# A fused two-layer graph network: the last node steps rotate over four PSUM banks and keep their residual sums in PSUM

## The chip, the cores and the metric

The kernel runs on one core of one Trainium2 chip. The metric is the device time of one execution in microseconds. The kernel before was timed three times: median 1397.04 us (1396.63 to 1398.41). All data are float32 but for a few constants.

## The reference

```python
edge_index = stack([src, dst])
x = _layernorm(x + L0(x, edge_index, edge_attr_16))   # messages, segment sum by dst, update MLP, layer norm
x = _layernorm(x + L1(x, src, dst))                   # two SAGE convolutions, mean over incoming edges
# L1: h = relu(x @ W_self1 + agg(x) @ W_neigh1 + b1); h @ W_self2 + agg(h) @ W_neigh2 + b2
```

There are 100,000 nodes of 64 features and 25,000 edges sorted by `dst`. A node without an incoming edge has an aggregate of zero, so its whole row depends only on itself; the kernel computes every node that way ("dense" or node steps) and computes the nodes that end an edge separately ("edge" chunks). The rows of the second kind are then written over those of the first.

## The kernel before

**Node steps.** There are 98 steps s of 1024 nodes, each a tile of 128 partitions x 512 values (8 rows of 64 per partition). The `f_` operations are layer L0 with its two norms; they leave the new row in the SBUF tile `f_x1`. The `g_` operations are layer L1 of the same step, all in one PSUM bank `bank_g(s)`: TensorE transposes `f_x1` into the bank (`g_in`), ScalarE copies it out (`g_xT_`), TensorE multiplies (`g_hp`), ScalarE applies relu (`g_relu`), TensorE multiplies into the bank again (`g_o`). Then VectorE adds the residual, bank + `f_x1`, into the SBUF tile `g_r` (`g_sum`); ScalarE squares `g_r` (`g_sq_`); VectorE reduces (`g_var_`), ScalarE takes the root (`g_root`), VectorE the reciprocal into `g_rstd` (`g_rec`); VectorE multiplies `g_r` by `g_rstd` into the SBUF tile `g_out` (`g_scale`); the SyncE queue stores `g_out` to the output in HBM (`store_o`).

**Edge chunks.** There are 49 chunks of 512 edges, in three passes spread over the node steps: stage 1 (messages and L0), stage 2 (first convolution), stage 3 (second convolution). GpSimd issues their indirect gathers. The finished edge rows stay in SBUF, in `held`.

**Order of the work.** The five instruction streams are written out by hand, as lists of calls for an iteration m (`stage1`, `stage2`, `stage3`, `rest`). From m = 72 on (`rest`) there are node steps only. `G_WIDE` is 65: steps up to 64 use the single bank `psG`, and steps 65 to 97, 33 of them, use `psM[2]` and `psG` in turn. The banks `psM[0]` and `psM[1]` serve stage 3 and then lie idle.

**The scatter.** When its gathers are through, GpSimd issues the scatter of the edge rows: 49 chunks x 4 indirect DMAs of 128 rows (L684), `held` to the output, with the row numbers in the SBUF tile `edges`. A chunk overwrites rows that node steps have stored, so it must wait until those have landed (`dense_landed`, on `out_stored`): because `dst` is sorted, chunk c needs only the steps up to its last `dst`. For the input of this case that is 92 steps for chunk 46, 96 for chunk 47 and all 98 for chunk 48. Chunk 48 waits by `landed(out_stored, 16, 2, ND)`. The program ends when all scatters have landed.

```python
elif c % 4 == 0:
    dense_landed(c + 3)
pool.wait_ge(t_out_sb, count(c))
for t in range(c * TC, (c + 1) * TC):
    pool.indirect_dma_start(out, bass.IndirectOffsetOnAxis(edges[:, SIDX, t:t + 1], 0), held[:, t * H:(t + 1) * H],
```

Of the kernel before, what the change touches and what calls it, by code (L numbers as in the profile page):

```python
# [19 lines left out]
def count(i, each=1, ring=1):  # L20

    return each * (i // ring + 1) if i >= 0 else 0


def wait(eng, sem, value):
    if value > 0:
        eng.wait_ge(sem, value)
# [14 lines left out]
def build_gnn(nc, x, src, dst, edge_attr, W_m1, b_m1, W_m2, b_m2, W_u1, b_u1, W_u2, b_u2, gamma, beta,  # L42
# [13 lines left out]
    DT = 8  # L56
# [14 lines left out]
    def node_step(m):  # L71
        return m - sum(k <= m for k in WITHOUT)
# [3 lines left out]
    F_WIDE, G_WIDE = node_step(M3), node_step(M4) - 2  # L76
# [32 lines left out]
    with ExitStack() as ctx:  # L109
        def sb(name, shape, dt=F32):  # L110
            return ctx.enter_context(nc.sbuf_tensor(name, shape, dt))

        def sem(name):
            return ctx.enter_context(nc.semaphore(name))

        def sems(name, n):
            return [sem(f"{name}{i}") for i in range(n)]

        def bank(name):
            return ctx.enter_context(nc.psum_tensor(name, [P, BANK], F32))  # L120

        psF = [bank("psF0"), bank("psF1")]
        psG = bank("psG")
        psM = [bank("psM0"), bank("psM1"), bank("psM2")]
# [8 lines left out]
            return [psE[0], psM[2]][c % 2]  # L133

        def bank_g(s):
            return psG if s < G_WIDE else [psM[2], psG][(s - G_WIDE) % 2]

        ident = sb("ident", [P, P])
        bd_c = sb("bd_c", [P, P])
# [58 lines left out]
        def ring(ap, n):  # L198
# [35 lines left out]
        f_xT, f_x1 = sb("f_xT", [P, 3, DW]), sb("f_x1", [P, 3, DW])  # L234
        f_U, f_sT, f_sq_a, f_sq_b, f_y = (sb(n, [P, 2, DW]) for n in ("f_U", "f_sT", "f_sq_a", "f_sq_b", "f_y"))
        f_var, f_std, f_rstd = (sb(n, [P, 2, 2, DT]) for n in ("f_var", "f_std", "f_rstd"))
        g_xT, g_h, g_r, g_sq, g_out = (sb(n, [P, 2, DW]) for n in ("g_xT", "g_h", "g_r", "g_sq", "g_out"))
        g_var, g_std, g_rstd = (sb(n, [P, 2, DT]) for n in ("g_var", "g_std", "g_rstd"))
# [40 lines left out]
        g_xT_ps, g_xT_sb, g_h_ps, g_h_sb, g_o_ps, g_r_sb, g_sq_sb, g_var_sb, g_std_sb, g_rstd_sb, g_out_sb = map(  # L279
            sem, "g_xT_ps g_xT_sb g_h_ps g_h_sb g_o_ps g_r_sb g_sq_sb g_var_sb g_std_sb g_rstd_sb g_out_sb".split())  # L280
# [21 lines left out]
        t_T_ps, t_T_sb, t_agg_sb, t_mean_sb, t_o_ps, t_sq_sb, t_var_sb, t_std_sb, t_rstd_sb, t_out_sb = map(  # L302
            sem, "t_T_ps t_T_sb t_agg_sb t_mean_sb t_o_ps t_sq_sb t_var_sb t_std_sb t_rstd_sb t_out_sb".split())
        rows_scattered = sems("rows_scattered", RING)

        def tiles(ap):
            return ap.rearrange("p (t f) -> p t f", f=H)
# [4 lines left out]
        def per_row(ap, n):  # L312
            return ap.unsqueeze(2).to_broadcast([P, n, H])
# [375 lines left out]
        def _(pe):  # L689
# [33 lines left out]
            def transposes(ps, rows, done):  # L723
                for k in range(BANK // P):
                    last = tr(ps[:, k * P:(k + 1) * P], rows[:, k * P:(k + 1) * P], ident[:, :])  # L725
                last.then_inc(done, 1)
# [33 lines left out]
            def g_in(s):  # L760
                pe.wait_ge(f_x1_sb, count(s))
                if s == G_WIDE:
                    pe.wait_ge(t_out_sb, NCH)
                else:
                    wait(pe, g_r_sb, count(s - (1 if s < G_WIDE else 2)))
                transposes(bank_g(s), f_x1[:, s % 3], g_xT_ps)

            def g_hp(s):
                pe.wait_ge(g_xT_sb, count(s))
                mm(bank_g(s)[:, :], bd_s1[:, :], g_xT[:, s % 2], start=True, stop=True).then_inc(g_h_ps, 1)  # L770

            def g_o(s):
                pe.wait_ge(g_h_sb, count(s))
                mm(bank_g(s)[:, :], pick[:, :], bias3[:, :], start=True, stop=False, skip_group_check=True)
                rows_out(bank_g(s), [(g_h[:, s % 2], bd_s2[:, :])], g_o_ps, begin=False)
# [93 lines left out]
            def begin(m):  # L869
                dense(g_hp, node_step(m - 2))  # L870
                dense(g_o, node_step(m - 2))
                dense(f_in, node_step(m))
                dense(g_in, node_step(m - 3))
                dense(f_u, node_step(m))
                dense(f_yT, node_step(m - 1))
                dense(f_sc, node_step(m - 1))
                dense(f_r, node_step(m))

            def stage1(m):
# [4 lines left out]
                edge(look2, c - 2)  # L884
                edge(m_hid_, c)
                dense(g_in, node_step(m - 2))
                dense(f_yT, node_step(m - 1))
                dense(f_in, node_step(m))
# [22 lines left out]
            def stage2(m):  # L911
                c = K2 * (m - M2)
                dense(g_in, node_step(m - 2))
                dense(f_in, node_step(m))
                dense(f_yT, node_step(m - 1))
                edge(q_in, c + 1)
                dense(g_hp, node_step(m - 2))
                dense(f_u, node_step(m))
                dense(f_sc, node_step(m - 1))
                dense(g_o, node_step(m - 2))  # L920
                dense(f_r, node_step(m))
                edge(q_h_, c + 1)
# [39 lines left out]
        def _(act):  # L962
# [49 lines left out]
            def square(into, of, src_sem, done, i):  # L1012
                act.wait_ge(src_sem, count(i))
                A(into, of, ACT.Square).then_inc(done, 1)  # L1014
# [37 lines left out]

            def g_sq_(s):
                wait(act, g_var_sb, count(s - 2))
                square(g_sq[:, s % 2], g_r[:, s % 2], g_r_sb, g_sq_sb, s)

            def g_root(s):
                std(g_std[:, s % 2], g_var[:, s % 2], g_var_sb, g_std_sb, s)
# [62 lines left out]
            def begin(m):  # L1121
                dense(g_relu, node_step(m - 3))
                dense(f_xT_, node_step(m))
                dense(f_root1, node_step(m - 1))
                dense(g_xT_, node_step(m - 2))
                dense(g_sq_, node_step(m - 3))
                dense(f_yg_, node_step(m - 1))
                dense(f_relu, node_step(m))
                dense(f_sq2_, node_step(m - 1))
                dense(f_root2, node_step(m - 1))  # L1130
                dense(f_sq1_, node_step(m))
                dense(g_root, node_step(m - 2))

            def stage1(m):
# [27 lines left out]
                edge(l_cnt, c)  # L1162
                dense(f_root2, node_step(m - 1))
                dense(g_sq_, node_step(m - 2))
                edge(n_sq1_, c + 1)
                edge(m_ea, c + 2)
# [4 lines left out]
            def stage2(m):  # L1171
                c = K2 * (m - M2)
                dense(g_root, node_step(m - 3))
                dense(f_root1, node_step(m - 1))
                edge(q_relu, c - 2)
                dense(g_xT_, node_step(m - 2))
                dense(f_xT_, node_step(m))
                dense(f_yg_, node_step(m - 1))
                edge(q_T_, c + 1)
                dense(g_relu, node_step(m - 2))  # L1180
                dense(f_relu, node_step(m))
                dense(f_sq2_, node_step(m - 1))
                edge(q_relu, c - 1)
                dense(f_root2, node_step(m - 1))
                dense(g_sq_, node_step(m - 2))
                dense(f_sq1_, node_step(m))
# [46 lines left out]
        def _(dve):  # L1233
# [134 lines left out]
            def scaled(into, of, rstd, n, rstd_sem, done, i):  # L1368
                dve.wait_ge(rstd_sem, count(i))
                V.tensor_tensor(tiles(into), tiles(of), per_row(rstd, n), ALU.mult).then_inc(done, 1)  # L1370

            def plus(into, a, b, src_sem, done, i):
                dve.wait_ge(src_sem, count(i))
                V.tensor_tensor(into, a, b, ALU.add).then_inc(done, 1)  # L1374
# [24 lines left out]

            def g_sum(s):  # L1400
                wait(dve, g_out_sb, count(s - 2))
                plus(g_r[:, s % 2], bank_g(s)[:, :], f_x1[:, s % 3], g_o_ps, g_r_sb, s)

            def g_var_(s):
                variance(g_var[:, s % 2], g_sq[:, s % 2], g_sq_sb, g_var_sb, s)
# [4 lines left out]
            def g_scale(s):  # L1410
                if s >= 2:
                    dve.wait_ge(out_stored[s % 2], count(s - 2, 16, 2))
                scaled(g_out[:, s % 2], g_r[:, s % 2], g_rstd[:, s % 2], DT, g_rstd_sb, g_out_sb, s)

            def scan(ring, k, done, c):

# [96 lines left out]
            def begin(m):  # L1513
                dense(g_sum, node_step(m - 3))
                dense(g_scale, node_step(m - 3))
                dense(f_sum, node_step(m - 1))
                dense(f_var2_, node_step(m - 1))
                dense(f_var1_, node_step(m))
                dense(f_rec1, node_step(m))
                dense(g_var_, node_step(m - 3))  # L1520
                dense(f_rec2, node_step(m - 1))
                dense(f_x1_, node_step(m - 1))
                dense(g_rec, node_step(m - 3))
                dense(f_scale, node_step(m))

            def stage1(m):
# [19 lines left out]
                edge(l_steps, c + 2)  # L1546
                edge(n_var2_, c)
                dense(g_sum, node_step(m - 2))
                edge(n_rec2, c)
                edge(n_x1_, c)  # L1550
# [107 lines left out]
```

## Time and profile before

| | |
|---|---|
| median of three executions | 1397.04 us |
| the profiled execution's own time | 1399.07 us |
| its span (first to last instruction) | 1396.6 us |
| TensorE busy / VectorE / ScalarE / GpSimd | 93% / 77% / 64% / 70% |
| first and last start of the scatter DMAs on GpSimd | 1123.9 and 1386.5 us |
| last start of `g_out` on VectorE | 1366.5 us |

The span is the profiled execution from its first to its last instruction; 2.47 us of that execution's own time lie outside it. Shares of busy time are means over stages. In the rows below PE is TensorE's matmuls, PEld its weight loads, DVE is VectorE, ACT is ScalarE, POOL is GpSimd and SPq the SyncE queue that issues DMAs. "Idle before" is the time in which the engine did nothing ahead of an instruction, followed by what ended it; "issue" means that nothing which the profile shows was waited for. Buffer numbers are left out of names, so `psM` is any of three banks and `f_x` is `f_x1`; a tile in the same line of a helper is told apart by its name.

### The profile page before, as it was taken

To read this page: it belongs to the slowest core of one execution; us is meant where nothing else is said; L and a number is where in the kernel's file an instruction comes from. 1 tells how busy PE (TensorE), PEld (TensorE's weight loads), DVE (VectorE), ACT (ScalarE), POOL (GpSimd) and SP (SyncE) were. 2 spreads that over 40 slices of the span, in tenths; PEclk is the share of its full clock that TensorE was granted. 3 is DMA by queue.
4 is the path that set the end of the run, shared out by engine and by line. 5 is a ranking of instruction groups with operands and counts; after the bars stand their busy time and mean duration, and the time that the engine had idled before them with its cause. 6 is when DMAs were issued, how large, how long until landed. Compare 5 with 4: busy or idle time off the path is not lost.

```text
span 1396.6 us, 27337 instructions
## 1 busy us (share of the span) xinstructions
PE 1295.8 (93%) x9228; PEld 1085.3 (78%) x9228; DVE 1080.3 (77%) x2107; ACT 891.3 (64%) x1815; POOL 978.2 (70%) x990
## 2 busy tenths in 40 slices
PE   0599999999999999789999999999999999999990
PEld 0477787777778777589898988888888888888870
DVE  2467777777777877577888777899999988888880
ACT  0356666666666666556665666777777777777760
POOL 4667777777777773466667771777777777777775
PEclk9899999999999999999999999999999999999995
DMA  6334445444443554277777785677777743333320
GB/s 112 80 70 113 108 96 116 113 109 109 115 108 89 121 122 85 66 196 189 191 182 196 180 208 131 156 182 168 181 185 169 171 118 93 96 98 98 99 84 33
DMA packets 298402, 179.36 MB, mean 128 GB/s; under 512 B 234088, under 2 KB 237514, under 8 KB 298212
## 3 DMA queue, kind: packets, MB, share of 16 engines
q1 hardware_dynamic: 265366, 144.78, 41.3%
q0 software_dynamic: 31360, 30.94, 10.7%
q10 hardware_dynamic: 1538, 1.90, 0.4%
q8 instruction: 75, 1.23, 0.4%
q14 instruction: 63, 0.52, 0.1%
HBM read 120.52 MB, written 60.01 MB: 129 GB/s over the span
## 4 chain that ended last, share of the span: by engine, by line
PE 90%; DVE 3%; DMA 2%; ACT 1%; issue 1%; POOL 1%; SPq 1%; ACTq 0%; DVEq 0%
PE psF L732 15%; PE psM L732 11%; PE psE L732 10%; PE psM L725 6%; PE psG L732 5%; PE psF L725 5%; PE psG L770 5%; PE psF L746 5%; PE psM L791 3%; PE psM L801 3%; PE psM L793 3%; PE psM L800 3%; PE psE L820 3%; PE psG L725 2%; PE psE L864 1%; PE psM L864 1%
## 5 line engine op out<-in xcount | busy, mean ns | idle before, releaser
L610 POOL DMA_INDIRECT er<-in_x,edges x376 | 376.2, 1001 | 136.0 <-issue 113.1
L610 POOL DMA_INDIRECT er<-x_rows,rows x196 | 185.2, 945 | 114.6 <-issue 53.0
L610 POOL DMA_INDIRECT er<-h_rows,rows x196 | 196.1, 1001 | 87.6 <-issue 59.4
L684 POOL DMA_INDIRECT out_rows<-held,edges x196 | 204.2, 1042 | 59.7 <-issue 59.7
L1420 DVE TENSOR_TENSOR_SCAN psM<-same,psM 64x512 f32<-64x512 f32 x98 | 125.2, 1278 | 11.5 <-DMA inv<-inv_line 4.8
L732 PE MATMUL psM<-bd_c,held 128*128 128x128 f32 x784 | 126.0, 277 | 0.5 <-DVE held L1374 0.5
L732 PE MATMUL psF<-bd_u,f_U 128*128 128x128 f32 x632 | 124.4, 279 | 0.8 <-ACT f_U L1010 0.8
L732 PE MATMUL psF<-bd_c,f_xT 128*128 128x128 f32 x632 | 124.2, 279 | 0.0
L1362 DVE TENSOR_REDUCE n_var<-held 128x8 f32<-128x512 f32 x98 | 66.8, 682 | 64.0 <-ACT held L1014 63.9
L732 PEld LDWEIGHTS psM<-bd_c,held 128*128 128x128 f32 x784 | 108.1, 193 | 8.7 <-DVE held L1374 4.4
L1018 ACT ACTIVATE f_std<-f_var,eps_c 128x8 f32<-128x8 f32 x196 | 58.0, 296 | 77.6 <-DVE f_var L1362 77.3
L732 PEld LDWEIGHTS psF<-bd_u,f_U 128*128 128x128 f32 x632 | 97.8, 195 | 2.4 <-ACT f_U L1010 2.4
L732 PEld LDWEIGHTS psF<-bd_c,f_xT 128*128 128x128 f32 x632 | 97.9, 196 | 0.0
L1014 ACT ACTIVATE held<-psM 128x512 f32<-128x512 f32 x98 | 58.5, 597 | 60.2 <-PE psM L732 59.8
L732 PEld LDWEIGHTS psG<-bd_s,g_h 128*128 128x128 f32 x648 | 85.3, 192 | 11.1 <-issue 8.3
L732 PEld LDWEIGHTS psF<-bd_c,f_sT 128*128 128x128 f32 x632 | 79.9, 195 | 17.1 <-DVE f_sT L1374 12.0
L732 PE MATMUL psF<-bd_c,f_sT 128*128 128x128 f32 x632 | 87.0, 282 | 1.8 <-DVE f_sT L1374 1.6
L1014 ACT ACTIVATE g_sq<-g_r 128x512 f32<-128x512 f32 x98 | 61.4, 627 | 41.9 <-DVE g_r L1374 41.8
L746 PE MATMUL psF<-f_xT,bd_u 128*128 128x512 f32 x158 | 84.1, 615 | 3.7 <-ACT f_xT L1002 3.7
L732 PE MATMUL psG<-bd_s,g_h 128*128 128x128 f32 x648 | 85.4, 275 | 0.0
L725 PE MATMUL psM<-ident,er 128*128 128x128 f32 x588 | 85.1, 274 | 0.0
L732 PE MATMUL psE<-bd_s,late 128*128 128x128 f32 x392 | 77.1, 278 | 6.6 <-DVE q_mean L1490 4.1
(228 smaller groups left out, 3580.7 us busy)
## 6 DMA issues: line engine op xcount, KB each, us to landing
xd<-in_x SPq DMA_DIRECT2D x98, 256.0 KB, 3.9
out_rows<-g_out SPq DMA_DIRECT2D x98, 256.0 KB, 2.0
held<-src_line SPq DMA_DIRECT2D x49, 256.0 KB, 4.1
x_rows<-held SPq DMA_DIRECT2D x98, 128.0 KB
same<-same_line SPq DMA_DIRECT2D x98, 128.0 KB
inv<-inv_line SPq DMA_DIRECT2D x98, 128.0 KB
h_rows<-late SPq DMA_DIRECT2D x98, 128.0 KB
same<-same_line SPq DMA_DIRECT2D x49, 130.0 KB
```

Of the source, the lines that this page charges most:

```text
L610: pool.indirect_dma_start(into, None, table, bass.IndirectOffsetOnAxis(index, 0)).then_inc(s, 16)
L684: pool.indirect_dma_start(out, bass.IndirectOffsetOnAxis(edges[:, SIDX, t:t + 1], 0), held[:, t * H:(t + 1) * H], None, bounds_check=bound ...
L725: last = tr(ps[:, k * P:(k + 1) * P], rows[:, k * P:(k + 1) * P], ident[:, :])
L732: last = mm(ps[:, k * P:(k + 1) * P], lhsT[:, k * P:(k + 1) * P], w, start=begin and n == 0, stop=n == n_last, skip_group_check=True)
L746: mm(bank_f(s)[:, :], bd_u1[:, :], f_xT[:, s % 3], start=True, stop=True).then_inc(f_u_ps, 1)
L770: mm(bank_g(s)[:, :], bd_s1[:, :], g_xT[:, s % 2], start=True, stop=True).then_inc(g_h_ps, 1)
L791: mm(ps[:, :], w_m1[:, :], m_xT[:, c % 3], start=True, stop=False, skip_group_check=True)
L793: last = mm(ps[:, t * P:(t + 1) * P], w_m1e[:, t], m_eaT[:, c % 2], start=False, stop=(t == TC - 1), skip_group_check=True)
L1014: A(into, of, ACT.Square).then_inc(done, 1)
L1018: A(into, var, ACT.Sqrt, bias=eps_c[:, :], scale=1.0 / H).then_inc(done, 1)
L1362: V.tensor_reduce(into, tiles(sq), AX_X, ALU.add).then_inc(done, 1)
L1420: V.tensor_tensor_scan(data, same[0:H, k % 3], data, carry, ALU.mult, ALU.add).then_inc(done, 1)
```

## The change

`bank_g` goes round four banks for steps 65 to 97. The residual sum of these steps is written back into the step's bank in place of `g_r`, and both its readers, the square and the last scaling, read the bank. A bank is written again by `g_in` only when the step that had it four steps before has been scaled; the first four of these steps wait for the sum of step 64. Steps up to 64 are as they were.

```diff
         def bank_g(s):
-            return psG if s < G_WIDE else [psM[2], psG][(s - G_WIDE) % 2]
+            return psG if s < G_WIDE else [psM[2], psG, psM[0], psM[1]][(s - G_WIDE) % 4]
+        def rows_g(s):
+
+            return g_r[:, s % 2] if s < G_WIDE else bank_g(s)[:, :]
@@ g_in (TensorE)
-                    wait(pe, g_r_sb, count(s - (1 if s < G_WIDE else 2)))
+                    wait(pe, *(((g_r_sb, count(s - 1)) if s < G_WIDE else (g_r_sb, count(G_WIDE - 1)) if s < G_WIDE + 4 else
+                                (g_out_sb, count(s - 4)))))
@@ g_sq_ (ScalarE)
-                square(g_sq[:, s % 2], g_r[:, s % 2], g_r_sb, g_sq_sb, s)
+                square(g_sq[:, s % 2], rows_g(s), g_r_sb, g_sq_sb, s)
@@ g_sum (VectorE)
-                plus(g_r[:, s % 2], bank_g(s)[:, :], f_x1[:, s % 3], g_o_ps, g_r_sb, s)
+                plus(rows_g(s), bank_g(s)[:, :], f_x1[:, s % 3], g_o_ps, g_r_sb, s)
@@ g_scale (VectorE)
-                scaled(g_out[:, s % 2], g_r[:, s % 2], g_rstd[:, s % 2], DT, g_rstd_sb, g_out_sb, s)
+                scaled(g_out[:, s % 2], rows_g(s), g_rstd[:, s % 2], DT, g_rstd_sb, g_out_sb, s)
```

## Rows read from the trace of the kernel before

**Rows 1.** The page: busy us per engine, and the chain by engine.
```profile
PE 1295.8 (93%) x9228; PEld 1085.3 (78%) x9228; DVE 1080.3 (77%) x2107; ACT 891.3 (64%) x1815; POOL 978.2 (70%) x990
...
PE 90%; DVE 3%; DMA 2%; ACT 1%; issue 1%; POOL 1%; SPq 1%; ACTq 0%; DVEq 0%
```

**Rows 2.** The scatter's line: ns min/median/max, first and last start; idle time before.
```profile
L684 POOL DMA_INDIRECT out_rows<-held,edges x196: 982/982/1373, 1123.9 to 1386.5; - x196
...
  issue: 59.7, 196
```

**Rows 3.** The page, costliest groups: the scatter (busy us, mean ns, idle before).
```profile
L684 POOL DMA_INDIRECT out_rows<-held,edges x196 | 204.2, 1042 | 59.7 <-issue 59.7
```

**Rows 4.** The chain that ended last, its end: start us, us, what.
```profile
1367.23 0.95 DMA out_rows<-g_out
...
1368.48 0.98 POOL out_rows L684
...
1386.50 0.98 POOL out_rows L684
```

**Rows 5.** Timeline of POOL: the long scatters (29 from 1155.25 to 1346.21), and neighbours.
```profile
1148.54 1.26 POOL L684 DMA_INDIRECT out_rows<-held,edges  x1 [0.30 <-issue]
...
1155.25 1.37 POOL L684 DMA_INDIRECT out_rows<-held,edges  x1 [0.31 <-issue]
...
1346.21 1.37 POOL L684 DMA_INDIRECT out_rows<-held,edges  x1 [0.30 <-issue]
1347.88 0.98 POOL L684 DMA_INDIRECT out_rows<-held,edges  x1 [0.30 <-issue]
...
1351.75 0.98 POOL L684 DMA_INDIRECT out_rows<-held,edges  x1 [0.31 <-issue]
1353.04 0.98 POOL L684 DMA_INDIRECT out_rows<-held,edges  x1 [0.30 <-issue]
```

**Rows 6.** Timeline of DVE: the last scalings beside those scatters, and one period.
```profile
1148.25 0.69 DVE L1370 TENSOR_TENSOR g_out<-g_r,g_rstd 128x512 f32<-128x512 f32 x1
...
1155.07 0.69 DVE L1370 TENSOR_TENSOR g_out<-g_r,g_rstd 128x512 f32<-128x512 f32 x1
...
1342.24 0.68 DVE L1374 TENSOR_TENSOR g_r<-psM,f_x 128x512 f32<-128x512 f32 x1
1343.46 0.20 DVE L1366 RECIPROCAL f_rstd<-f_std 128x8 f32<-128x8 f32 x1 [0.54 <-ACT f_std L1018]
...
1346.03 0.69 DVE L1370 TENSOR_TENSOR g_out<-g_r,g_rstd 128x512 f32<-128x512 f32 x1
...
1347.55 0.68 DVE L1374 TENSOR_TENSOR f_sT<-psF,f_xT 128x512 f32<-128x512 f32 x1
...
1352.05 0.69 DVE L1370 TENSOR_TENSOR g_out<-g_r,g_rstd 128x512 f32<-128x512 f32 x1
...
1352.96 0.69 DVE L1370 TENSOR_TENSOR f_x<-psF,f_rstd 128x512 f32<-128x512 f32 x1
...
1357.10 0.69 DVE L1370 TENSOR_TENSOR g_out<-g_r,g_rstd 128x512 f32<-128x512 f32 x1
```

**Rows 7.** Groups by line and shape, DVE and ACT, whole span: busy us, mean ns.
```profile
L1420 DVE TENSOR_TENSOR_SCAN psM<-same,psM 64x512 f32<-64x512 f32 x98 | 125.2, 1278 | 11.5 <-DMA inv<-inv_line 4.8 <-ACT late L998 3.0 <-PE psM L725 0.4
L1430 DVE TENSOR_TENSOR_SCAN m_agg<-same,m_agg,psM 65x512 f32<-65x512 f32 x48 | 61.0, 1270 | 2.2
L1002 ACT ACTIVATE held<-psM,vecs 128x512 f32<-128x512 f32 x49 | 33.5, 684 | 0.1
L1006 ACT ACTIVATE psM<-psM,rest_c,vecs 128x512 f32<-128x512 f32 x49 | 35.2, 744 | 14.5 <-PE psM L725 14.5
```

**Rows 8.** One stretch: busy us of PE, PEld, DVE, ACT, POOL; clock, DMA share, GB/s.
```profile
1341.00:1347.82 6.82, 6.82 (x51) 5.78 (x50) 5.73 (x12) 5.16 (x11) 5.30 (x5) 1.00 0.18 61
```

**Rows 9.** Timeline, PEld: the transposes of f_x for step 95 (`g_in`).
```profile
1348.57 0.47 PEld L725 LDWEIGHTS psM<-ident,f_x 128*128 128x128 f32 x4
```

**Rows 10.** The store of g_out: engine, count, KB, median us to landing.
```profile
out_rows<-g_out SPq DMA_DIRECT2D x6, 256.0 KB, 2.0
```

## The prediction

> **What bounds the kernel now.** I read the page's busy shares first and its chain beside them [rows 1]. Both point at TensorE: 93% busy, 90% of the chain. That is true of the work up to 1363 us and says nothing on what ends the span, so the next view was the end of the chain [rows 4]. There the reader sees the store of the last `g_out` leave at 1367.23 us and after it nothing but scatters on GpSimd, the last starting at 1386.50. The chain hangs the scatter of 1368.48 on that store. But a chunk is four scatters of 1.287 us each, so chunk 48, which alone needs all stores, begins at 1386.50 - 3 x 1.287 = 1382.64; the scatter at 1368.48 belongs to chunk 45, which needs no such store. So I asked the scatter's own line [rows 2, 3]: 196 instructions from 1123.9 to 1386.5 us, 204.2 us busy, and 59.7 us idle in 196 pieces, 0.305 us each, all "issue". 204.2 + 59.7 = 263.9 us is the whole way from the first start to the last end (1386.5 + 0.98 - 1123.6). GpSimd has never waited for anything in it. From 1124 us on the kernel is bound by this one queue, not by TensorE, whose node steps are stored some 13 us before the first scatter that needs the last of them. What the change does to TensorE, ScalarE and VectorE counts only if it touches this queue or if it uses up that lead.
>
> **What the queue costs, and what the last scaling does to it.** A scatter takes 982 ns at the median but up to 1373 [rows 2]. The POOL timeline shows the long ones: 29 of 1.36 or 1.37 us, one in each period of 6.82 us, from 1155.25 to 1346.21, and before them one of 1.26 at 1148.54 [rows 5]. The VectorE timeline shows what runs at their start: each time `g_out<-g_r,g_rstd`, which began 0.18 us earlier (1346.03 against 1346.21; 1155.07 against 1155.25), and 0.29 earlier in the older case [rows 6]. The ends follow the scaling and not the scatter's start: 1346.21 + 1.37 = 1347.58 is 0.86 us behind the scaling's end at 1346.72; 1148.54 + 1.26 = 1149.80 is 0.86 behind 1148.94, though this scatter came 0.11 us later in the scaling. A scatter that starts inside this scaling waits for its end and then does its remaining 0.86 us. Where the scatter started first it isn't lengthened: 1351.75 against the scaling at 1352.05. Other VectorE operations that run when a scatter starts don't lengthen it: at 1347.88 `f_sT<-psF,f_xT` (from 1347.55) is running, at 1353.04 `f_x<-psF,f_rstd` (from 1352.96), which is the same multiply of 128 x 512 by the same kind of broadcast scale, only out of PSUM; both scatters take 0.98 [rows 5, 6]. What sets the scaling of `g_r` apart is that both its inputs lie in SBUF. The change makes it an operation of the second kind.
>
> The same pages fit a rule. The Trainium skill, "SBUF — State Buffer", section "Who interferes with whom", says that a VectorE instruction with two SBUF inputs contends with a GpSimd instruction that reads SBUF, and that the later one blocks. By that rule, the trace agrees: the scatter reads its row numbers from `edges`. The same section adds, as inferred, that an earlier probe saw `tensor_tensor` not hold up descriptor generation, which needs the write side. By that remark the stall would not go with the input, and the time would stay at 1397; it belongs to the first rival.
>
> **The sum.** The rotation is locked: five scatters at 0.982 + 0.305 = 1.287 us are 6.435 us, and the stall of 0.385 makes them exactly the 6.82 of a node step, so the scatter meets every scaling at the same phase.
> - Removed: the scalings of steps 65 to 93 stall one scatter each, 29 x (1.37 - 0.982) = 29 x 0.387 = 11.2 us. Cross-check: 171 steps of 1.286 from 1155.25 give 1375.2, and the last really starts at 1386.50, 11.3 later. The four scalings behind 1350 us stall nothing now. The stall at 1148.54 belongs to step 64 and stays.
> - The end: the last scatter starts at 1386.5 - 11.2 = 1375.3, chunk 48 at 1382.6 - 11.2 = 1371.4. Chunk 48 must find all stores landed: `g_out` of step 97 leaves at 1367.23 and such a store lands 2.0 us later [rows 4, 10], 1369.2. So 2.2 us of lead remain and no new wait. Chunk 47 would start at 1366.3 and needs step 95, scaled at 1357.10 [rows 6] and so landed near 1360; chunk 46 and those before it have more. The full 11.2 us come through; the most that can come through is 11.2 + 2.2 = 13.4.
> - `g_sum` now writes PSUM. The trace has no such add. From below: zero or a few ns less. From above, by the nearest rows [rows 7]: a VectorE scan into PSUM takes 1278 ns against 1270 into SBUF, +8 ns; a ScalarE activation in place in PSUM 744 against 684 into SBUF (it also has a second operand), +60 ns. I take +8, by the same engine. Either is covered: the next instruction in VectorE's queue waits 0.54 us for `f_std` [rows 6]. Without that cover +60 ns would be 33 x 0.06 = 2.0 us on the node steps, still under the 2.2 us of lead.
> - `g_sq_` and `g_scale` read PSUM instead of SBUF. Scalings out of PSUM take 0.69 us as the one out of SBUF does [rows 6]. Taken at zero; both bounds lie within 0.03 us on engines with idle time (VectorE 5.73 busy of 6.82, ScalarE 5.16 [rows 8]).
> - The four banks and the new wait on TensorE. `g_in` of step 95 begins at 1348.57 [rows 9]; the old wait was for the sum of step 93, ended at 1342.92 [rows 6], 5.6 us before; the new one for the scaling of step 91, two periods before the one at 1346.03, so ended near 1333.1, 15.5 us before. Queued behind it are `f_sc`, `f_u` and the rest of TensorE's list, and they aren't held up. The added banks are free: step 65 waits for the last edge result. Cost and gain zero. With TensorE busy in 6.82 of 6.82 us [rows 8], the period of a node step stays 6.82.
>
> Of the profiled execution's 1399.07 us, 2.47 lie outside the span; nothing there changes: 1399.07 - 11.2 = 1387.9. The median shown is 2.03 lower than that execution, so I forecast 1397.04 - 11.2 = 1385.8 us.
>
> **The rivals.**
> 1. The stall stays. It is tied to something that the change keeps, such as the scaling's write to SBUF or its small SBUF operand `g_rstd`. For it: the rows show coincidence, not cause. Against it: `f_x<-psF,f_rstd` writes SBUF and reads such an operand, and stalls nothing. Then all is as before, 1397.0 us. Chance 0.07.
> 2. Part of it is lost again. Once the lock is gone the scatters drift through all phases (6.82 is 5.3 scatters), and either they meet some other operation that holds them up, or the node steps become late by 2 to 8 us and chunk 48 waits for the last store. For it: the lead is only 2.2 us. Against it: in the 14 scatters between 1347.88 and 1364.6 phases drift and none is lengthened. Late by 5 us, say, chunk 48 starts 5 - 2.2 = 2.8 us late: 1388.6; half of the gain lost is 1391.4. Chance 0.11.
> 3. Slower: the node steps stretch by so much that they set the end. The place is `g_sum` in VectorE's queue, ahead of `f_rec1` and `f_scale`, on which TensorE's `f_yT` waits. The end lies beyond that of before once the node steps are late by more than 11.2 + 2.2 = 13.4 us, 0.41 us for each of 33 steps; as the 0.54 us idle is used up first, the add would have to grow by at least 0.95 us. With 1.1 us it would give 33 x (1.1 - 0.54) - 13.4 = +5.1, 1402 us. Against it: +0.008 and +0.06 are the nearest rows. Chance 0.03.
> 4. The queue gains a little more, because unprofiled executions issue faster and now stall longer in the lock. Bounded by the lead: 1397.04 - 13.4 = 1383.6. Chance 0.05.
>
> **How the numbers follow.** The forecast, 1384.5 to 1387.5 us, has 0.74. The range 1383.4 to 1390.5 adds rival 4 and most of rival 2, some 0.87. Faster by over 0.2% (2.8 us, about what can be told from no change) is the forecast with rivals 2 and 4: 0.90. Rival 1 with a small gain is "same", 0.07, slower 0.03.
>
> **What would show it.** Right: the scatter's line at a maximum near 1.0 us but for a few before 1155 us, its busy time at 204.2 - 11.2 = 193.0 and idle at 59.7, last start near 1375.3; the `g_out<-psM` and `<-psG` groups near 690 ns; the last `g_out` still near 1366.5. Wrong: scatters of 1.37 us beside scalings out of PSUM (rival 1), an idle piece of over 0.3 us before chunk 48 (rival 2 or 3), a node period other than 6.82 us, or long scatters beside other operations.

## The result, and the profile after

The changed kernel takes 1387.12 us at the median of six executions (1384.21 to 1388.29), that of before 1397.06 (1395.15 to 1398.41). The ratio is 0.9923, 95% interval 0.9913 to 0.9933: 9.4 to 12.2 us faster. The profiled execution took 1387.71 us with a span of 1385.3, against 1399.07 and 1396.6 before: 11.4 and 11.3 us less. The forecast was 1385.8 us, 11.2 us less.

The page first: busy us per engine, the chain by engine, and the scatter's group (which answers to [rows 3]).

```profile
span 1385.3 us, 27337 instructions
PE 1299.1 (94%) x9228; PEld 1086.8 (78%) x9228; DVE 1079.3 (78%) x2107; ACT 891.9 (64%) x1815; POOL 969.4 (70%) x990
...
PE 58%; POOL 26%; issue 9%; DVE 3%; DMA 2%; ACT 1%; SPq 1%; ACTq 0%; DVEq 0%; POOLq 0%
...
L688 POOL DMA_INDIRECT out_rows<-held,edges x196 | 193.1, 985 | 59.8 <-issue 59.2
```

The scatter is 204.2 - 193.1 = 11.1 us less busy over the same 196 instructions, and no other group that bears the same names on both pages has moved by anything near that, but for `g_o`'s weight loads, which the four banks spread over more names. The chain by engine has moved a great deal (TensorE 90% to 58%), though TensorE's work and its pace are the same: it now runs through GpSimd's gathers of earlier stages instead. The kernel with four banks alone (below) has the same 58% and is as slow as the kernel before: that a share of this chain changes is no sign that a stage has changed.

The scatter's own line of the changed kernel: ns min/median/max, first and last start, and what ended the idle time before it (answers to [rows 2]).

```profile
L688 POOL DMA_INDIRECT out_rows<-held,edges x196: 982/982/1255, 1123.5 to 1375.2; - x196
...
  issue: 59.2, 194
  DMA out_rows<-g_out: 0.6, 2
```

The longest one left, 1.25 us at 1148.21, lies under step 64's scaling, which still reads `g_r`. From there on none is over 0.99. The idle time is 59.8 us as before: the two pieces put down to a store are the same 0.30 us as all others, so the queue waits for nothing. From first to last start it takes 251.63 us by the timeline (1123.53 to 1375.16), against 262.65 before (1123.85 to 1386.50).

The timeline of the changed kernel in the node steps, VectorE and GpSimd (answers to [rows 5, 6]):

```profile
1318.39 0.69 DVE L1375 TENSOR_TENSOR g_out<-psM,g_rstd 128x512 f32<-128x512 f32 x1
1318.51 0.98 POOL L688 DMA_INDIRECT out_rows<-held,edges  x1 [0.31 <-issue]
...
1338.85 0.69 DVE L1375 TENSOR_TENSOR g_out<-psM,g_rstd 128x512 f32<-128x512 f32 x1
1339.11 0.98 POOL L688 DMA_INDIRECT out_rows<-held,edges  x1 [0.30 <-issue]
...
1345.67 0.69 DVE L1375 TENSOR_TENSOR g_out<-psM,g_rstd 128x512 f32<-128x512 f32 x1
```

The scatters don't avoid the scalings. 13 of them start 0.12 to 0.52 us into one of the 33 scalings, and all take 0.98 us; before, every scatter that started 0.18 to 0.39 us into a scaling was held up. The period of a node step is 1345.67 - 1338.85 = 6.82 us, unchanged.

The VectorE groups between 1150 and 1345 us (busy us, mean ns, idle before), of the kernel before and of the changed one:

```profile
L1370 DVE TENSOR_TENSOR g_out<-g_r,g_rstd 128x512 f32<-128x512 f32 x28 | 19.4, 692 | 2.9
L1374 DVE TENSOR_TENSOR g_r<-psM,f_x 128x512 f32<-128x512 f32 x15 | 10.2, 682 | 0.0
```

```profile
L1379 DVE TENSOR_TENSOR psM<-psM,f_x 128x512 f32<-128x512 f32 x22 | 15.2, 690 | 0.0
L1375 DVE TENSOR_TENSOR g_out<-psM,g_rstd 128x512 f32<-128x512 f32 x21 | 14.5, 692 | 2.2
```

The residual sum written to PSUM takes 690 ns at the mean, the one into SBUF took 682, so the write costs 8 ns. The scaling out of PSUM takes 692 ns, as the one out of SBUF did.

### The profile page after: what moved, and what is told of

Its sections match the earlier page's. It is cut to its first block, busy times and chain, and to the rows that moved or that the text cites. A ratio compares the mean times of both kernels' runs of the same rounds, so it can differ in the third digit from the quotient of the medians.

```text
span 1385.3 us, 27337 instructions
## 1 busy us (share of the span) xinstructions
PE 1299.1 (94%) x9228; PEld 1086.8 (78%) x9228; DVE 1079.3 (78%) x2107; ACT 891.9 (64%) x1815; POOL 969.4 (70%) x990
## 3 DMA queue, kind: packets, MB, share of 16 engines
q8 instruction: 75, 1.23, 0.4%
## 4 chain that ended last, share of the span: by engine, by line
PE 58%; POOL 26%; issue 9%; DVE 3%; DMA 2%; ACT 1%; SPq 1%; ACTq 0%; DVEq 0%; POOLq 0%
POOL er L614 25%; PE psF L736 13%; PE psE L736 10%; PE psF L729 4%; PE psF L750 4%; PE psM L729 4%; PE psG L775 4%; PE psG L736 4%; PE psM L736 2%; PE psG L729 2%; PE psE L869 2%; PE psM L869 1%; PE psM L775 1%; PE psE L729 1%; PE psE L750 1%
## 5 line engine op out<-in xcount | busy, mean ns | idle before, releaser
L688 POOL DMA_INDIRECT out_rows<-held,edges x196 | 193.1, 985 | 59.8 <-issue 59.2
L1425 DVE TENSOR_TENSOR_SCAN psM<-same,psM 64x512 f32<-64x512 f32 x98 | 125.2, 1277 | 11.2 <-DMA inv<-inv_line 4.7
L736 PEld LDWEIGHTS psG<-bd_s,g_h 128*128 128x128 f32 x584 | 76.9, 192 | 10.8 <-issue 8.3
L729 PEld LDWEIGHTS psM<-ident,er 128*128 128x128 f32 x588 | 69.6, 144 | 16.1 <-issue 15.0
L1379 DVE TENSOR_TENSOR f_sT<-psF,f_xT 128x512 f32<-128x512 f32 x79 | 53.8, 681 | 33.0 <-ACT psF L1011 33.0
```

What stands on the lines that cost most here:

```text
L736: last = mm(ps[:, k * P:(k + 1) * P], lhsT[:, k * P:(k + 1) * P], w, start=begin and n == 0, stop=n == n_last, skip_group_check=True)
L1425: V.tensor_tensor_scan(data, same[0:H, k % 3], data, carry, ALU.mult, ALU.add).then_inc(done, 1)
```

## The experiments

Each run below is compared with the kernel before on the same chip. Beside the medians the table has the time from the first to the last scatter start in the profiled execution, by its timeline, and the longest scatters: these two leave out what varies ahead of the scatter (the first start lies between 1122.1 and 1125.0 us over the runs).

| kernel | median us | before beside it | ratio, 95% | scatter first to last us | longest scatter ns, and how many of its kind in steps 65 on |
|---|---|---|---|---|---|
| before | 1397.06 | | | 262.65 | 1373, 29 |
| after | 1387.12 | 1397.06 | 0.9913 to 0.9933 | 251.63 | none |
| four banks only | 1398.49 | 1398.76 | 0.9984 to 1.0005 | 262.64 | 1374, 29 |
| sum in PSUM, two banks | 1387.92 | 1398.76 | 0.9906 to 0.9939 | 251.47 | none |
| reciprocal in PSUM, `g_r` in SBUF | 1387.62 | 1398.76 | 0.9903 to 0.9936 | 251.56 | none |
| after + multiply of two SBUF inputs | 1396.60 | 1398.76 | 0.9974 to 0.9993 | 261.26 | 1372, 24 (and two of 1.23 and 1.27 us) |
| after + multiply out of PSUM | 1389.49 | 1398.42 | 0.9916 to 0.9949 | 251.94 | none |
| after + `tensor_scalar` of one SBUF input | 1389.29 | 1398.58 | 0.9915 to 0.9948 | 252.88 | 12 of 1.01 to 1.21 us |
| before + 0.05 us for TensorE | 1399.04 | 1398.58 | 0.9995 to 1.0015 | 264.25 | 1428, 29 |
| before + 0.11 us for TensorE | 1402.28 | 1398.42 | 1.0014 to 1.0033 | 265.90 | 1471, 29 |
| before + 0.22 us for TensorE | 1393.62 | 1398.42 | 0.9947 to 0.9975 | 256.61 | 1503, 9 (and one of 1.18 us) |
| after + 0.22 us for TensorE | 1394.08 | 1398.42 | 0.9950 to 0.9978 | 257.57 | none |

**The two parts of the change, one at a time.** First the banks alone:

```diff
-            return psG if s < G_WIDE else [psM[2], psG][(s - G_WIDE) % 2]
+            return psG if s < G_WIDE else [psM[2], psG, psM[0], psM[1]][(s - G_WIDE) % 4]
-                    wait(pe, g_r_sb, count(s - (1 if s < G_WIDE else 2)))
+                    wait(pe, g_r_sb, count(s - 1 if s < G_WIDE else max(s - 4, G_WIDE - 1)))
```

> Four banks for steps 65 to 97, residual sum still in the SBUF tile g_r; g_in waits for the sum of four steps before. Theory (the gain is the scatter queue's stall under a scaling with two SBUF inputs): no change from before, 1397 us, 29 scatters of 1.37 us, scatter line 204 us busy. Rival (the rotation frees TensorE): most of the gain is here, about 1387 us.

It takes 1398.49 us against 1398.76 (ratio 0.9984 to 1.0005), with 29 scatters of 1.37 us. The rotation by itself brings nothing. The scatter's line:

```profile
L684 POOL DMA_INDIRECT out_rows<-held,edges x196: 982/982/1374, 1123.5 to 1386.1; - x196
```

Then the sum in PSUM with the two banks of before:

```diff
-            return psG if s < G_WIDE else [psM[2], psG, psM[0], psM[1]][(s - G_WIDE) % 4]
+            return psG if s < G_WIDE else [psM[2], psG][(s - G_WIDE) % 2]
-  (g_r_sb, count(G_WIDE - 1)) if s < G_WIDE + 4 else (g_out_sb, count(s - 4))
+  (g_r_sb, count(G_WIDE - 1)) if s < G_WIDE + 2 else (g_out_sb, count(s - 2))
```

> Residual sum in PSUM, but only the two banks of before; g_in waits for the scaling of two steps before (it ended 1.9 us before g_in begins, by the trace of before: 1346.72 against 1348.57). Theory: all of the gain, 1387 us, scatter line 193 us busy, node period 6.82 us. Rival (four banks are needed for it): g_in waits, the node period grows over 6.82 us and part of the gain is lost, 1389 us or more.

1387.92 us, the whole gain, at a node period of 6.82 us. Its longest scatter, as in the changed kernel, is that under step 64's scaling:

```profile
L688 POOL DMA_INDIRECT out_rows<-held,edges x196: 982/982/1267, 1124.6 to 1376.1; - x196
```

The scaling of two steps before has ended by the time `g_in` would begin, so the other two banks aren't needed for it.

**Is it that both inputs lie in SBUF?** Here the wide input stays in SBUF and the small one leaves it.

```diff
+        def rstd_g(s):
+            return g_rstd[:, s % 2] if s < G_WIDE else psM[0][:, s % 2 * DT:(s % 2 + 1) * DT]
-                reciprocal(g_rstd[:, s % 2], g_std[:, s % 2], g_std_sb, g_rstd_sb, s)
+                reciprocal(rstd_g(s), g_std[:, s % 2], g_std_sb, g_rstd_sb, s)
-                scaled(g_out[:, s % 2], g_r[:, s % 2], g_rstd[:, s % 2], DT, g_rstd_sb, g_out_sb, s)
+                scaled(g_out[:, s % 2], g_r[:, s % 2], rstd_g(s), DT, g_rstd_sb, g_out_sb, s)
```

> As before, with g_r in SBUF, but the reciprocal of steps 65 to 97 is written to eight columns of the idle bank psM[0], so the scaling reads its wide input from SBUF and the small one from PSUM. Theory (it takes two SBUF inputs): the stalls go, 1387 us, scatter line 193 us busy. Rival 1 (the wide read of g_r from SBUF holds the scatter up, whatever the other input): 29 scatters of 1.37 us stay, 1397 us. Rival 2 (the write of g_out): also 1397 us.

1387.62 us, and no scatter of steps 65 on is stalled. The scatter's line, a scatter that starts 0.18 us into a scaling as the long ones did before, and the scaling's group (between 1150 and 1345 us) of this kernel:

```profile
L687 POOL DMA_INDIRECT out_rows<-held,edges x196: 982/982/1251, 1124.3 to 1375.8; - x196
```

```profile
1155.49 0.69 DVE L1373 TENSOR_TENSOR g_out<-g_r,psM 128x512 f32<-128x512 f32 x1
1155.67 0.98 POOL L687 DMA_INDIRECT out_rows<-held,edges  x1 [0.30 <-issue]
```

```profile
L1373 DVE TENSOR_TENSOR g_out<-g_r,psM 128x512 f32<-128x512 f32 x28 | 19.3, 688 | 2.9
```

The scaling still reads 512 values of each partition from SBUF and writes as many to SBUF, in the same time. Neither is what stalls a scatter; the second SBUF input is, though it has only eight values a partition. (What of the scatter's own work is held up isn't shown.) This edit needs no bank for the sums: sixteen columns of an idle bank do.

**The stall put back, and its control.** In the changed kernel one more instruction stands ahead of the last scaling, in steps 65 to 93. Its result isn't used.

```diff
             def g_scale(s):
+                if G_WIDE <= s < ND - 4:
+                    dve.wait_ge(g_rstd_sb, count(s))
+                    V.tensor_tensor(tiles(g_r[:, 0]), tiles(g_r[:, 1]), per_row(g_rstd[:, s % 2], DT), ALU.mult)
```

> The changed kernel with one more VectorE multiply of 128 x 512 ahead of g_scale in steps 65 to 93, both inputs in SBUF (g_r and g_rstd, result not used). Theory: scatters that start in it stall, and as five scatters of 1.287 us are 0.385 us short of the node period of 6.82 us they lock to it: 29 stalls of about 0.385 us, scatter line 204 us busy, 1397 us; node period unchanged, since VectorE has 1.1 us free in it. Rival (the stall was not the inputs' doing, the gain came from elsewhere): 1387 us with scatters of 0.98 us.

In the control the wide input is `tiles(bank_g(s)[:, :])` in place of `tiles(g_r[:, 1])`; nothing else differs.

> The changed kernel with the same extra multiply at the same place in the same 29 steps as in c1_extra_two_sbuf, output and small input unchanged, but its wide input is the step's bank in PSUM instead of g_r. Theory (two SBUF inputs make the stall): no scatter is stalled, 1387 us. Rival (any extra VectorE work there, or any multiply that writes SBUF, holds the scatters up): 1396 us, as c1_extra_two_sbuf gave.

The first takes 1396.60 us, the second 1389.49, against 1398.76 and 1398.42 for the kernel before. In scatter time that is 261.26 and 251.94 us, the latter within 0.5 of the other three without stalls at this node period. The control's 1389.49 lies above the 1387 expected; in the profiled executions its scatter began at 1124.98 us against 1123.53 in the changed kernel, and it took 0.3 us longer. In the control 17 scatters start inside the extra multiply, and none takes over 0.99 us; one of them, as far into it as the stalled ones were:

```profile
1347.06 0.69 DVE L1418 TENSOR_TENSOR g_r<-psM,g_rstd 128x512 f32<-128x512 f32 x1
1347.25 0.98 POOL L688 DMA_INDIRECT out_rows<-held,edges  x1 [0.30 <-issue]
```

So the stall can be put back at will by an instruction that nothing depends on, and it goes when one input moves to PSUM. The first stands 1.4 us below the 262.65 of the kernel before because the stalls pause once. Its timeline (GpSimd and VectorE, the extra multiply is L1418) shows where:

```profile
1201.62 0.69 DVE L1418 TENSOR_TENSOR g_r<-g_r,g_rstd 128x512 f32<-128x512 f32 x1
1201.80 1.37 POOL L688 DMA_INDIRECT out_rows<-held,edges  x1 [0.30 <-issue]
...
1208.63 0.98 POOL L688 DMA_INDIRECT out_rows<-held,edges  x1 [0.31 <-issue]
1208.66 0.69 DVE L1418 TENSOR_TENSOR g_r<-g_r,g_rstd 128x512 f32<-128x512 f32 x1
```

This multiply came 7.04 us after the last one and not 6.82. The scatter, which would have started 0.18 us into it, started 0.03 ahead of it and wasn't held up; the stalls came back only at 1229.22, so that 26 of the 29 are there. The same step, 73, takes 7.04 us in the control too, where nothing is stalled, so the delay doesn't come from the scatters; what it does come from isn't shown. But it says that the stalls aren't a fixed tax: a slower node step could end them. That was tried on purpose.

**More work for TensorE in the kernel of before.** Steps 65 to 97 do their bias matmul once more, over 512, 256 or 128 columns; the second one overwrites the first.

```diff
             def g_o(s):
                 pe.wait_ge(g_h_sb, count(s))
+                if s >= G_WIDE:
+                    mm(bank_g(s)[:, 0:512], pick[:, :], bias3[:, 0:512], start=True, stop=False, skip_group_check=True)
                 mm(bank_g(s)[:, :], pick[:, :], bias3[:, :], start=True, stop=False, skip_group_check=True)
```

> The kernel of before, with more work for TensorE: each of steps 65 to 97 does its bias matmul (96 x 128 by 96 x 512, bf16, about 0.22 us by the trace) twice. Theory (a scatter queue locked to the node steps, five scatters and a stall in each period): the stall that the lock would need is 7.03 - 6.435 = 0.60 us, more than a scatter starting in the scaling can get (0.57 less what it started late), so the lock breaks, few scatters stall, and although the node steps end some 7 us later the kernel gets faster: the last chunk then waits for the last store, landing near 1376.5, which gives 1391 us. Rival 1 (TensorE bounds the kernel): 7 us slower, 1405 us. Rival 2 (a plain lead of 13 us, no lock: the stalls stay 0.39 us each): no change, 1398 us.

> The kernel of before with half of that dose (a second bias matmul over 256 columns, about 0.11 us for each of steps 65 to 97). The lock would need a stall of 6.93 - 6.435 = 0.49 us, a scatter that starts 0.08 us into the scaling. Rows show no stall at 0.03 us and one at 0.18, so this lies between: theory gives either 1389 us (lock broken, chunk 48 about 1.5 us late) or, if the lock holds, 29 stalls of 0.49, 3 us slower than before, 1401 us; it can't give 1398. Rival (no lock): 1398 us.

> The kernel of before with a quarter of the dose (a second bias matmul over 128 columns, about 0.05 us a step). The half dose held the lock, so this must too: the lock needs 6.87 - 6.435 = 0.44 us a step, 29 x 0.05 = 1.5 us slower than before, 1400 us. Rival (the half dose was slower for TensorE's own work and not for the lock): no stall changes, and with a lead of 13 us nothing is slower, 1398 us.

0.05 us more a step: 1399.04 us (expected 1400), within the noise of no change, and 1.6 us more from first to last scatter (expected 1.5). 0.11 us more: 1402.28 us, slower by 2.0 to 4.6 us, and 3.3 us more from first to last scatter (expected 3). 0.22 us more: 1393.62 us, 3.5 to 7.4 us faster than before, though TensorE, 100% busy in this stretch, does more work in each step. Expected were 1391: the profiled execution took 1391.07, with chunk 48 waiting 0.3 us for the last store, and the median is 2.6 us above that. The timeline with 0.11 us more (GpSimd and VectorE):

```profile
1306.97 0.69 DVE L1372 TENSOR_TENSOR g_out<-g_r,g_rstd 128x512 f32<-128x512 f32 x1
1307.05 1.46 POOL L684 DMA_INDIRECT out_rows<-held,edges  x1 [0.30 <-issue]
```

and with 0.22 us more:

```profile
1294.24 0.69 DVE L1372 TENSOR_TENSOR g_out<-g_r,g_rstd 128x512 f32<-128x512 f32 x1
1294.31 1.48 POOL L684 DMA_INDIRECT out_rows<-held,edges  x1 [0.30 <-issue]
...
1301.24 0.98 POOL L684 DMA_INDIRECT out_rows<-held,edges  x1 [0.30 <-issue]
1301.28 0.69 DVE L1372 TENSOR_TENSOR g_out<-g_r,g_rstd 128x512 f32<-128x512 f32 x1
...
1307.67 0.98 POOL L684 DMA_INDIRECT out_rows<-held,edges  x1 [0.30 <-issue]
1308.31 0.69 DVE L1372 TENSOR_TENSOR g_out<-g_r,g_rstd 128x512 f32<-128x512 f32 x1
1308.96 0.98 POOL L684 DMA_INDIRECT out_rows<-held,edges  x1 [0.31 <-issue]
```

With 0.11 us the period is 6.93 us, and each scatter that meets the scaling starts 0.08 us into it instead of 0.18, so it waits 0.10 longer: five scatters and a stall still make one period. With 0.22 us the period is 7.04, and a full one asks for a scatter that starts before the scaling. It does, at 1301.24, and isn't held up. In the next period one starts 0.65 us into the scaling of 1308.31, when only its last 0.04 us are left, and loses nothing by it. In the third one is caught again. That is one stall of 1.48 to 1.50 us in three periods, nine in all instead of 29, and one of 1.18 under the last scaling.

**The same work in the changed kernel:**

> The same extra bias matmul in the changed kernel. Theory (the lead of the node steps is 2.2 us there): the node steps end about 7 us later, chunk 48 waits about 5 us for the last store, 1392 us, and with it the same time as the kernel of before with the same extra work. Rival (the queue alone bounds): no change from the changed kernel, 1387 us. Rival (TensorE was the bound all along): 7 us more, 1394 us.

1394.08 us, 7 us more than the changed kernel at its own median and what the kernel before gives with the same dose (ratios 0.9950 to 0.9978 and 0.9947 to 0.9975). Expected were 1392; the median is the number of the rival by which TensorE had been the bound all along (1394), so the median can't decide and the timeline has to. Its end, GpSimd and VectorE:

```profile
1364.57 0.69 DVE L1377 TENSOR_TENSOR g_out<-psM,g_rstd 128x512 f32<-128x512 f32 x1
1368.06 0.98 POOL L688 DMA_INDIRECT out_rows<-held,edges  x1 [0.55 <-issue]
...
1371.93 0.98 POOL L688 DMA_INDIRECT out_rows<-held,edges  x1 [0.30 <-issue]
...
1375.18 0.69 DVE L1377 TENSOR_TENSOR g_out<-psM,g_rstd 128x512 f32<-128x512 f32 x1
1378.64 0.98 POOL L688 DMA_INDIRECT out_rows<-held,edges  x1 [5.73 <-issue]
```

Chunk 47 waits 0.55 - 0.30 = 0.25 us for the store of step 95, and chunk 48 5.73 - 0.30 = 5.4 us for the last store. The page names no releaser for either wait ("issue"): only its length tells it from the 0.30 of every scatter. From first to last start the scatter takes 5.9 us more than in the changed kernel, less than the 33 x 0.22 = 7.3 us of added work; the rest of the 7 us is a scatter that began 1.4 us later. So the lead took up a part of the delay, as the theory has it, and that rival falls.

How much lead there is can be read from these rows. A chunk that waits for a store starts 3.46 to 3.49 us behind the start of that step's scaling (1375.18 to 1378.64, 1364.57 to 1368.06), and 3.45 in the kernel before with the same dose (1371.40 to 1374.85). In the changed kernel the last scaling starts at 1366.10, so chunk 48 could have started at 1369.6; it started at 1371.30. The lead is 1.7 us, where the prediction has 2.2.

Not all of the delay was the added matmul. TensorE was busy for 5.34 of the 8.00 us from 1362 to 1370 at a granted clock of 1.00, and from 1370.17 to 1372.29 the clock was 0.50, the lower of its two levels (1.2 GHz). There the last eight matmuls of step 97 took 1.91 us; in the changed kernel they took 1.06 at full clock. That is 0.85 us of this execution that the expectation didn't have.

**Another kind of instruction.** In place of the extra multiply stands `V.tensor_scalar(g_r[:, 0], g_r[:, 1], 1.0, None, ALU.mult)`.

> The changed kernel with another extra VectorE instruction at the place of c1_extra_two_sbuf, in the same 29 steps: a tensor_scalar multiply of 128 x 512 in float32 with one SBUF input (g_r) and SBUF output. It asks whether two SBUF inputs are the only kind that stalls a scatter. By the theory taken alone (two inputs only): no scatter over 1.0 us, 1387 to 1389 us. Rival (a one-input instruction SBUF to SBUF can take the pair too; the Trainium skill, page SBUF - State Buffer, section Who interferes with whom, says so of tensor_scalar): scatters that start in it are lengthened to its end and 0.86 us more; as the nearest row (tensor_scalar of 128 x 512, 483 ns) leaves a stall of at most 0.36 us, below the 0.385 of the lock, they drift and only some are hit, 1388 to 1391 us.

The time doesn't decide (1389.29 us, the control's 1389.49), the rows do:

```profile
1182.34 0.43 DVE L1418 TENSOR_SCALAR g_r<-g_r 128x512 f32<-128x512 f32 x1
1182.43 1.19 POOL L688 DMA_INDIRECT out_rows<-held,edges  x1 [0.30 <-issue]
```

The scatter ends at 1183.62, 0.85 us behind the `tensor_scalar`'s end at 1182.77, by the same measure as under the scaling. Seven scatters start inside a `tensor_scalar`; six of them take 1.07 to 1.21 us, and the seventh, which starts 0.29 us into it, 0.99. The theory that only two SBUF inputs stall a scatter falls here; the rival holds. The rule of the Trainium skill, "SBUF — State Buffer", section "Who interferes with whom", that `tensor_scalar` can take the shared pair with a single SBUF input, is borne out by these rows. The reduction (128 x 512 from SBUF), of which the same kernels run three a step, lengthens none.

The other six of the twelve are of another kind. They take 1.01 or 1.02 us and start 0.47 us ahead of the `tensor_scalar`:

```profile
1168.23 1.02 POOL L688 DMA_INDIRECT out_rows<-held,edges  x1 [0.30 <-issue]
1168.70 0.43 DVE L1418 TENSOR_SCALAR g_r<-g_r 128x512 f32<-128x512 f32 x1
```

Scatters that start 0.40 or 0.60 us ahead of a scaling with two SBUF inputs take 0.98, so this isn't the same wait. The other way round, the `tensor_scalar` of 1223.26 takes 0.54 us in place of 0.43 beside a scatter that started 0.69 us ahead of it. What either one waits for isn't shown; each is small.

## Why the prediction was right, point by point

- **What bounds the kernel: shown.** GpSimd's scatter queue sets the end. An extra instruction on VectorE that nothing needs makes the scatter 9.3 us longer than its control (261.26 and 251.94 us; at the medians 1396.60 and 1389.49, as the control's scatter began 2.2 us later), and 7 us of more work for TensorE made the kernel before faster.
- **The stall under the scaling is that of its two SBUF inputs: shown**, by moving the wide input out of SBUF (the change, and the two-bank kernel), by moving the small one, and by putting the pair back. Rival 1, a write to SBUF or the small operand alone, falls with the same runs: the multiply out of PSUM reads `g_rstd` and writes SBUF. The remark of the Trainium skill that was weighed against it, "SBUF — State Buffer", section "Who interferes with whom", that a `tensor_tensor` didn't hold up descriptor generation, doesn't carry over to a scatter that reads its row numbers from SBUF: here it costs 0.39 us each time.
- **29 x 0.387 = 11.2 us:** 11.1 less busy, 11.0 from first to last start, 11.3 in the span. The rest of the span's difference is a scatter that began 0.3 us earlier. The six timed executions give 9.4 to 12.2; that their median is 1.3 us above the forecast is within what one kernel's executions differ by (1384.21 to 1388.29).
- **The whole gain comes through: right. The 2.2 us of lead: too much by 0.5.** Chunk 48 began at 1371.30 (forecast 1371.4) and waited for nothing. The prediction let it start 2.7 us behind the start of the last scaling (1366.5 to 1369.2, with 2.0 us for the landing); the runs in which it waits show 3.45. With the last scaling 0.4 us earlier than forecast (1366.10), 1.7 us of lead are left. The sum didn't hang on it, but the bound of 13.4 us on the gain should read 12.9, and the +60 ns for `g_sum`, 2.0 us without cover, would not have fitted under it.
- **`g_sum` +8 ns:** 690 against 682. **The square and the scaling out of PSUM at no cost:** 597 ns against 626 for the square, 692 for both scalings. **The banks and the new wait:** 1398.49 against 1398.76 with the banks alone.
- **What the prediction had and didn't use.** It worked out that five scatters and the stall make up the 6.82 us exactly, and yet took the stall as 0.387 us and the 13 us by which the node steps were ahead as time to spare; only rival 4 lets the stall grow. In the kernel of before the stall is what is left of the period, 6.82 - 6.435, and grows with it (1.37, 1.42, 1.47 us per scatter at periods of 6.82, 6.87 and 6.93), until the period is too long for it and most stalls vanish. No step of the sum hung on that, since the change leaves the period alone. But the 13 us weren't free: 0.05 and 0.11 us more for TensorE a step cost their full amount over 29 steps in scatter time (1.6 and 3.3 us).

## What to carry to other kernels

Where an in-order queue ends the kernel, add up its own busy and idle time from first to last instruction before believing the chain of waits; if the sum is the whole stretch, it alone is the bound, and what other engines do counts only by how it lengthens that queue's instructions. If a median of 0.98 us stands beside a maximum of 1.37, find out in the timeline what runs at the start of the long ones; if they recur once in every period of another loop, the two may be locked, and then the stall's price depends on the period. Moving one operand of a two-input VectorE instruction to PSUM, even one of a few columns, takes it out of the way of such a scatter; this was seen for a float32 multiply of 128 x 512.

## What the runs showed of the hardware

- A scatter issued by GpSimd with its row numbers in SBUF is held up by a VectorE multiply with two SBUF inputs if it starts 0.04 us or more behind that one's start (1209.86 against 1209.82, in the kernel of before with 0.22 us more for TensorE): it ends 0.86 us behind the end of the multiply, where undisturbed it takes 0.98 in all (so one that starts in the multiply's last 0.12 us loses nothing). A scatter that starts 0.03 to 0.04 us ahead isn't held up (1301.24 against 1301.28), and the multiply takes its usual 0.69 us.
- Between the two the multiply is what is held up, by 0.01 to 0.06 us in four runs. In the kernel before one scatter starts 0.03 us behind the scaling, takes its 0.98, and the scaling takes 0.75:

```profile
1362.02 0.75 DVE L1370 TENSOR_TENSOR g_out<-g_r,g_rstd 128x512 f32<-128x512 f32 x1
1362.05 0.98 POOL L684 DMA_INDIRECT out_rows<-held,edges  x1 [0.30 <-issue]
```

- A second input of 128 x 8 values, broadcast, is enough for it.
- A `tensor_scalar` of 128 x 512 float32 with one SBUF input, which takes 0.43 us, holds up a scatter in the same way. A multiply (`tensor_tensor`) with its wide or its small input in PSUM, and a `tensor_reduce` from SBUF, don't.
- A 128 x 512 float32 sum written by VectorE into the PSUM bank that it reads takes 690 ns against 682 into SBUF; ScalarE's square of 128 x 512 takes 597 ns out of PSUM and 626 out of SBUF.
